# Rows leave the gated loop by plain stores, and sorted blocks are collected by indexed loads

**Trace summary.** How to read it: one execution, slowest core, us unless ns; L and a number is a source line. 1 busy time by engine, 2 the same in 40 slices (tenths; PEclk the granted TensorE clock), 3 DMA queues, 4 the chain that set the end, 5 groups by cost and what they waited for, 6 DMA issues and landing times.

```text
span 1453.6 us, 31426 instructions
## 1 busy us (share of the span) xinstructions
PE 1293.3 (89%) x10046; PEld 1041.9 (72%) x10047; DVE 816.9 (56%) x1739; ACT 762.6 (52%) x2905; POOL 495.9 (34%) x674
## 2 busy tenths in 40 slices
PE   6978689889889858888779999989989999998999
PEld 5754355455445447666668888879988888887999
DVE  3764365556456653333546655566664666566664
ACT  2324555565466563333566666574257666666432
POOL 2344665665566431112253233230011332332100
PEclk9999899999999779999889999999999999999999
DMA  6230000000000020001310000002001000000000
GB/s 231 79 113 25 5 12 1 12 11 4 8 11 11 8 112 30 29 29 30 90 30 5 5 4 7 0 1 96 0 0 63 5 5 4 4 4 1 9 22 29
DMA packets 21378, 41.58 MB, mean 29 GB/s; under 512 B 2928, under 2 KB 16368, under 8 KB 20592
## 3 DMA queue, kind: packets, MB, share of 16 engines
q1 hardware_dynamic: 18096, 34.01, 6.8%
q0 software_dynamic: 3200, 6.56, 1.8%
HBM read 34.01 MB, written 8.91 MB: 30 GB/s over the span
## 4 chain that ended last, share of the span: by engine, by line
PE 66%; POOL 9%; issue 8%; DVE 7%; ACT 5%; DMA 2%; SPq 1%; DVEq 0%; POOLq 0%; ACTq 0%
PE bank L1024 57%; PE bank L1037 9%; ACT p L1815 2%; DVE stats L1474 1%; POOL rstd L1994 1%; POOL xn L2009 1%; POOL p L2044 1%; POOL kv L2044 1%; DMA ctxT<-in_ctxT 1%; POOL x_all L2080 1%; DVE pT L1444 1%; DMA xn<-x_sorted 1%; DVE nmax L1562 1%; POOL o L2044 1%; POOL x_sorted L2071 1%
## 5 line engine op out<-in xcount | busy, mean ns | idle before, releaser
L1562 DVE TENSOR_REDUCE nmax<-bank 128x4 f32<-128x512 f32 x256 | 165.2, 683 | 138.8 <-PE bank L1024 138.2
L1815 ACT ACTIVATE p<-bank,nmax 128x128 f32<-128x128 f32 x512 | 180.5, 389 | 82.4 <-DVE nmax L1562 82.3
L1444 DVE COPY pT<-bank 128x512 f32<-128x512 f32 x256 | 165.0, 681 | 95.9 <-PE bank L1037 95.4
L2044 POOL TENSOR_TENSOR p<-p,rshare 128x512 f32<-128x512 f32 x128 | 132.1, 1052 | 219.5 <-DVE rshare L1569 219.4
L1024 PE MATMUL bank<-w_ff_rounded,hT_rounded 128*128 128x256 f32 x768 | 167.7, 286 | 4.2 <-ACT w_ff_rounded L1955 3.8
L1024 PE MATMUL bank<-kv,hT 64*128 64x128 f32 (+2 forms) x1280 | 148.6, 361 | 1.0 <-ACT p L1815 0.9
L1024 PEld LDWEIGHTS bank<-w_ff_rounded,hT_rounded 128*128 128x128 f32 x768 | 129.9, 194 | 5.4 <-issue 4.1
L1024 PE MATMUL bank<-pT,kv 128*32 128x128 f32 (+1 forms) x2048 | 117.0, 292 | 16.9 <-DVE pT L1444 7.2
L1024 PEld LDWEIGHTS bank<-pT,kv 128*32 128x32 f32 (+1 forms) x2048 | 82.0, 128 | 68.9 <-issue 35.2
L1815 ACT ACTIVATION_READ_ACCUMULATOR p<-bank,nmax 128x1 f32 x512 | 117.0, 228 | 0.0
L1024 PE MATMUL bank<-w_ff_rounded,o_rounded 128*128 128x256 f32 (+1 forms) x472 | 115.5, 290 | 0.6 <-issue 0.6
(11 more groups left out here) (213 smaller groups left out, 3334.5 us busy)
## 6 DMA issues: line engine op xcount, KB each, us to landing
ctxT<-in_ctxT SPq DMA_DIRECT2D x32, 128.0 KB, 2.4
w_att<-in_w2a SPq DMA_DIRECT2D x1, 3072.0 KB
w_att<-in_w3a SPq DMA_DIRECT2D x1, 3072.0 KB
w_ff<-in_w1b SPq DMA_DIRECT2D x4, 688.0 KB, 6.6
w_att<-in_w1a SPq DMA_DIRECT2D x1, 2304.0 KB
x_sorted<-in_x POOLq DMA_DIRECT2D x4, 576.0 KB, 11.5
xn<-x_sorted SPq DMA_DIRECT2D x18, 128.0 KB, 2.0
y_sorted<-o SPq DMA_DIRECT2D x18, 128.0 KB, 1.7
```

Source lines behind the costliest of these rows:

```text
L1444: dve.tensor_copy(dst, src).then_inc(sems[s[0], "copied"], 1)
L1562: dve.tensor_reduce(nmax[:, s[4], :], bank[:, :].rearrange("p (h t) -> p h t", h=QUAD), AX_X, ALU.max, negate=True).then_inc(sems[s[0], "m ...
L1815: t = act.activation(p[:, part], bank[:, part], ACT.Exp, bias=nmax[:, g, j:j + 1], accum_out=rsum[:, g, j:j + 1])
L2044: t = pool.tensor_tensor(p, p, rshare[:, g + n, :].unsqueeze(2).broadcast_to([P, QUAD, P]), ALU.mult)
```

**Starting point.**

| what | before |
|---|---|
| time, median of 3 | 1456.5 us (1454.38 to 1459.31) |
| profiled execution: its own time, its span | 1455.64 us, 1453.6 us |
| TensorE matmuls busy | 1293.3 us (89%) |
| VectorE, ScalarE, GpSimd busy | 816.9, 762.6, 495.9 us |
| granted TensorE clock, mean | 0.955 |
| indexed DMAs issued by GpSimd | 16 scatters, 16 returns |
| gated loop's turns, by the timeline | about 164 to 470 us |
| MLP loop, by the timeline | about 548 to 703 us |

**Computes.**

```
def expert_mask(tt):                        # which tokens are "v", the others are "l"
    vm = zeros(tt.shape, bool)
    vm[:, :-1] = (tt[:, :-1] == 1) & (tt[:, 1:] == 1)
    return vm
# self-attention with v_* or l_* weights by token, then cross-attention, then
h = rms_norm(x, ln_post_attn_w)
x = x + where(vm, (silu(h @ v_gate) * (h @ v_up)) @ v_down,
                  (silu(h @ l_gate) * (h @ l_up)) @ l_down)
```

**Patch.** Each half turn of the gated loop now ends with a plain store by SyncE of its two rows of the state to DRAM. The MLP's blocks are loaded by indexed DMAs that GpSimd issues, from a list of source rows that 32 matmuls of one-hot tables make; the tables come from VectorE at the entry of the gated loop, with the index arithmetic that GpSimd did there. GpSimd's MLP loop is unrolled and issues the next block's load after each block's statistics, and the first half's returns in its last turns. The 3 MB load of the next attention's weights moves behind the second turn's stores of the MLP. The statistics of the next block stand ahead of the first gate third in the MLP's body.

```diff
@@ gated_sides: the last slot
-                ([], of_v(("cv", v), ("cq", v)) + keys_c[1:], here(("cdense", u, 1), ("end", u), ("scatter", u)))]
+                ([], of_v(("cv", v), ("cq", v)) + keys_c[1:], here(("cdense", u, 1), ("end", u)))]
@@ steps_mlp1
-        return (of_v(("gu", v, 0)) + ahead(("norm_self", u)) + here(("hT", u, 0)) + of_v(("gu", v, 1))
+        return (ahead(("norm_self", u)) + of_v(("gu", v, 0)) + here(("hT", u, 0)) + of_v(("gu", v, 1))
                 + ahead(("scale_mlp", u)) + here(("hT", u, 1)) + ahead(("xT1", u)) + of_v(("gu", v, 2))
                 + here(("down", u)))
@@ Phase
+        if index == 2:
+            self.once += [("place", 0)] + [("load", u, it) for it in range(2) for u in range(UNITS)]
...
         if index == 3:
-            self.once += [("gather", b) for b in range(B)]
+            self.once += [("gather", b) for b in range(HALF_ROWS, B)]
@@ ORDER[2]: place.0 and load.0.0 at its head, load.1.0 behind nT.1,
@@           load.0.1 behind xT1.0, load.1.1 behind xT1.1, without the scatters
@@ ORDER[3]: without gather.0 to gather.7
@@ sync, gated loop (unrolled)
+            def store_x(it, u):
+                sp.wait_ge(*after(PHASES[1], it, ("end", u), "done"))
+                h, at = divmod(UNITS * ROWS * it + ROWS * u, HALF_ROWS)
+                sp.dma_start(x_rows[h][:, at:at + ROWS, :], x_all[:, rows(it, u), :]).then_inc(x_out[u], 16)
@@ sync, MLP
                     for u in range(UNITS):
-                        load_block(0, u)
-                    ended(PHASES[1])
-                    sp.dma_start(w_att[:, 0:W2A_COLS], dram["w2a"]).then_inc(weights_att, 16)
...
-                    load_block(1, A_)
+                        store_x(ITERS - 1, u)
                     for it in range(ph.iters):
-                        if it + 1 < ph.iters:
-                            load_block(it + 1, B_)
-                        store_block(it, A_)
-                        if it + 2 < ph.iters:
-                            load_block(it + 2, A_)
-                        store_block(it, B_)
+                        for u in range(UNITS):
+                            store_block(it, u)
+                        if it == 1:
+                            sp.dma_start(w_att[:, 0:W2A_COLS], dram["w2a"]).then_inc(weights_att, 16)
...
@@ tensor
+            def place_rows(ph, it, s, bank):
+                pe.wait_ge(indexed, INDEXED)
+                for h in range(HALVES):
+                    to = bank[:, h * BLOCKS:(h + 1) * BLOCKS]
+                    for b in range(HALF_ROWS):
+                        row_at = h * HALF_ROWS + b
+                        mm(to, lane_hot[:, row_at, :], block_hot[:, row_at, 0, :], b == 0, False)
+                        t = mm(to, lane_hot[:, row_at, :], block_hot[:, row_at, 1, :], False, b == HALF_ROWS - 1)
+                t.then_inc(setup_pe, 1)
@@ vector: index_rows, run at the entry of the gated loop, 16 operations in a chain, the largest of them
+                then(dve.tensor_tensor(lane_hot, to.unsqueeze(2).broadcast_to([P, B, P]),
+                                       lane.unsqueeze(1).broadcast_to([P, B, P]), ALU.is_equal))
...
@@ gpsimd
-            def scatter(ph, it, s, bank):
...
-                    pool.tensor_copy(dest_here[:, u, :], dest[:, rows(it, u)])
-                    pool.tensor_copy(staged[u], x_all[:, rows(it, u), :]).then_inc(staged_done, 1)
...
-                for b in range(ROWS):
-                    pool.indirect_dma_start(x_sorted, bass.IndirectOffsetOnAxis(to[b], 0), x_of[b], None)\
-                        .then_inc(scattered[u], 16)
+            def load_block(it, u):
+                k = UNITS * it + u
+                for w in range(UNITS):
+                    pool.wait_ge(x_out[w], STORES_OF_X * (k // BLOCKS + 1))
+                pool.wait_ge(*after(PHASES[2], 0, ("place", 0), "copied"))
+                if it == 0:
+                    pool.wait_ge(*after(PHASES[1], ITERS - 1, ("nT", u), "mm"))
                 else:
+                    pool.wait_ge(*after(PHASES[2], it - 1, ("xT1", u), "mm"))
+                pool.indirect_dma_start(x_block[u], None, x_rows[k // BLOCKS].rearrange("p b d -> (p b) d"),
+                                        bass.IndirectOffsetOnAxis(src[:, k:k + 1], 0)).then_inc(block_in[u], 16)
...
-            def index_rows():
...
+            RETURNS = {(6, A_): (0, 1), (6, B_): (2, 3), (7, A_): (4,), (7, B_): (5,), (8, A_): (6,), (8, B_): (7,)}
+            def norm_block(ph, it, s, bank):
+                u = s[1]
+                to_rstd(ph, it, s, bank)
+                if ph.index != 2 or it == 0:
+                    return
+                if it + 1 < ph.iters:
+                    load_block(it + 1, u)
+                for row_at in RETURNS.get((it, u), ()):
+                    gather_row(row_at)
@@ gpsimd, entry of phase 0: the prefill of the sorted rows is gone
-                        pool.dma_start(x_sorted[i * n:(i + 1) * n, :], x_rows[i * B * P // 4:i * B * P // 4 + n, :] if i < 3
-                                       else x_rows[B * P - n:B * P, :]).then_inc(scattered[i % UNITS], 16)
```

More of the change, by code:

```diff
@@ L99 @@
 BLOCKS = HALF_ROWS + 1
-SORTED = HALVES * BLOCKS * P
 TAIL_FROM = FF1 - P
@@ L364 @@
     "cv": "mm copied", "coT": "copied", "cdense": "mm", "xT1": "mm hi lo", "gu": "mm silu product", "hT": "mm hi lo",
-    "scatter": "", "mrow": "done", "ctx2": "near lo hi", "half": "done", "nT2_low": "",
+    "place": "copied", "mrow": "done", "ctx2": "near lo hi", "half": "done", "nT2_low": "",
     "down": "mm copied", "q2": "mm copied", "k2": "mm copied", "v2": "mm copied", "oT2": "mm hi lo", "oT2_low": "",
@@ L411, in __init__ @@
                      for late, kind in enumerate(kinds) if 0 <= i - late < len(self.once)]
+        if index == 2:
+            self.once += [("place", 0)] + [("load", u, it) for it in range(2) for u in range(UNITS)]
+            self.place["place", 0], self.of_kind["place"], self.after["place"] = 0, 0, 1
         if index == 3:
-            self.once += [("gather", b) for b in range(B)]
+            self.once += [("gather", b) for b in range(HALF_ROWS, B)]
         jobs = [s for s, _ in body if "mm" in EVENTS[s[0]]]
@@ L425, in __init__ @@
             of = {"gu": lambda s: s[2], "hT": lambda s: 3 + s[2], "xT1": lambda s: 5, "down": lambda s: 6 + s[1]}
-            self.bank = {s: of[s[0]](s) for s in jobs}
+            self.bank = {s: of[s[0]](s) for s in jobs} | {("place", 0): 5}
         if index in (3, 5):
@@ L477 @@
     2: """
-        mix.self.1.0.0 scores_cross.cross.0.0.0 turn.self.1.0.2 turn.self.1.0.3 scores_cross.cross.0.0.1
+        place.0 load.0.0 mix.self.1.0.0 scores_cross.cross.0.0.0 turn.self.1.0.2 turn.self.1.0.3 scores_cross.cross.0.0.1
         mix.self.1.0.1 share.self.1.1.2 ctx.1.0 turn.self.1.1.0 turn.self.1.1.1 scores_cross.cross.0.0.2
@@ L486 @@
         turn_cross.cross.0.1.0 turn_cross.cross.0.1.1 finish.experts.0 ck.1 spread_cross.1.0 nT.1
-        round.experts.3 split.experts.2 mix_cross.cross.0.1.0 turn_cross.cross.0.1.2 turn_cross.cross.0.1.3
+        load.1.0 round.experts.3 split.experts.2 mix_cross.cross.0.1.0 turn_cross.cross.0.1.2 turn_cross.cross.0.1.3
         cdense.0.0 cq.1 mix_cross.cross.0.1.1 half.0 finish.experts.1 round.experts.4 cv.1
@@ L490 @@
         split.experts.3 finish.experts.2 scores_cross.cross.1.0.3 cdense.0.1 round.experts.5 end.0
-        share_cross.cross.1.0.0 scatter.0 scores_cross.cross.1.1.0 split.experts.4 scores_cross.cross.1.1.1
+        share_cross.cross.1.0.0 scores_cross.cross.1.1.0 split.experts.4 scores_cross.cross.1.1.1
         share_cross.cross.1.0.2 turn_cross.cross.1.0.0 turn_cross.cross.1.0.1 finish.experts.3 norm_self.0
@@ L498 @@
         mix_cross.cross.1.1.0 finish.experts.8 split.experts.10 turn_cross.cross.1.1.2 turn_cross.cross.1.1.3
-        cdense.1.0 finish.experts.9 xT1.0 mix_cross.cross.1.1.1 half.1 finish.experts.10 coT.1.1 norm_self.1
-        gu.0.0 cdense.1.1 end.1 scatter.1 gu.0.1 scale_mlp.1 gu.0.2 xT1.1 round.experts.11 round.experts.12
+        cdense.1.0 finish.experts.9 xT1.0 load.0.1 mix_cross.cross.1.1.1 half.1 finish.experts.10 coT.1.1 norm_self.1
+        gu.0.0 cdense.1.1 end.1 gu.0.1 scale_mlp.1 gu.0.2 xT1.1 load.1.1 round.experts.11 round.experts.12
         split.experts.11 round.experts.13 split.experts.12 finish.experts.11 round.experts.14 split.experts.13
@@ L620, in build @@
         indexed = sem("indexed")
-        staged_done = sem("staged")
-        scattered = [sem(f"scattered{u}") for u in range(UNITS)]
+        x_out = [sem(f"x_out{u}") for u in range(UNITS)]
         block_in = [sem(f"block_in{u}") for u in range(UNITS)]
@@ L663, in build @@
         counts = sb("counts", [P, 2, B])
[L664 to L669, removed]
+        running = sb("running", [P, 2, HALVES, 2 * HALF_ROWS])
+        place = sb("place", [P, 2, B])
+        token_at = sb("token_at", [P, B])
+        block_at = sb("block_at", [P, BLOCKS + 1])
```

(161 more changed lines are left out.)

35 lines of the change are left out of this document (1 added, 34 removed).

**After the run.** The edit saved 4.1% of the run time.

| what | before | after |
|---|---|---|
| time, median | 1455.44 us (4 runs, 1451.51 to 1459.31) | 1395.33 us (4 runs, 1393.78 to 1396.65) |
| ratio | | 0.9587, 95% interval 0.9558 to 0.9615 |
| profiled execution: its own time, its span | 1455.64 us, 1453.6 us | 1395.01 us, 1393.2 us |

What follows compares the result with a forecast made beforehand. TensorE fills most of the gated loop, stopping for scaled rows from GpSimd; it also waits for blocks in the MLP. Terms 18 + 0 + 11 + 17 + 3 = 49 us off 1456.5 give 1407 us, range 1388 to 1434.

Steps and rivals of the forecast that it cites:

- The scatters in front of the scaling: Gated loop: five GpSimd scatters just before a scaling each make TensorE wait 3.7 us; 18 us come back.
- The index arithmetic: Ahead of the gated loop's longest wait: moved from GpSimd to VectorE, estimated 6 us there, 3 us gained.
- The 32 matmuls that make the list of source rows: On TensorE: cost some 3 us, cancelling the gain from moving the index arithmetic.
- The entry of the MLP: Second block's load queued behind the 3 MB weight load; moving that later returns 8 us, perhaps 3 us by better clock.
- The MLP loop: TensorE waits 21.7 us over 16 waits for scaled blocks; statistics ahead of the gate third give 17 us.
- The dropped prefill and the early returns: Prefill of the sorted rows dropped and first half's output returned early: together 3 us gained.
- The feared way to slower: MLP: GpSimd, waiting for transposes, delays other unit's statistics 2 us in 18 blocks; about 1492 us; slower 0.04.

**Why the prediction was right in its total, and which of its terms missed.**

The forecast was 1407 us (1388 to 1434), and the kernel takes 1395.33 us: the direction and the main mechanism held, but the term of the scatters was sized at less than half, and others were too large. That the total came so close is in part luck, as these misses cancel: the scatters and the dropped prefill gave some 22 and 4 us more than forecast, the MLP loop and its entry some 10 and 3 to 5 us less.

**The scatters in front of the scaling, 18 us forecast, about 40 us measured. This is the main cause of the result.** The forecast said that GpSimd's scatter delays the scaled rows, that TensorE waits 3.7 us for them in each of five half turns, and that these waits come back. The mechanism held: with nothing but the six scatters of the loop left out, the old kernel took 1416.0 in place of 1456.6 us, and with six small power operations, 4 us of GpSimd's time and no DMA, put in front of each scaling the new kernel took 1439.2 in place of 1395.3 us. The step that failed is "5 x 3.7 = 18 us": it counted the wait, a little short, and left out what follows it. 3.7 us is the mean over seven waits; the five behind scatters are 4.24 to 4.77 us. Behind the wait of 4.24 us the next four groups of matmuls ran at 1.2 GHz (granted clock 0.50) and took 6.82 us; without the wait they run at 2.4 GHz (1.00) and take 3.70 us. A half turn so gives 3.9 + 3.1 = 7.0 us. And there are six scatters: the one at the end of the loop's last turn delays GpSimd's next product in place of a scaling, TensorE waits 1.91 us for it, and the groups behind it run slow too (2.08 us at 474.32, 1.13 in the new kernel). The rows to see it were in the trace of the old kernel: its half turns have a mean granted clock of 0.93, and groups of eight transposes took 1.97 us behind the wait and 1.09 us elsewhere. The Trainium skill, on the page "TensorE: Matmul & The Clock Gate", section "What's actually happening", says that a gate lets either all pulses of the clock or half of them through, depending on how busy the array has been; the stretches at 0.50 and 1.00 agree.

**The index arithmetic, 3 us forecast, about nothing measured.** It was to take 6 us on VectorE in place of 8 us on GpSimd. TensorE's wait at that place was 9.31 us before, for the scaled rows, and is 9.49 us now, for VectorE's copies of the transposed scores, as the timelines of TensorE show. Before:

```profile
166.75 1.97 PE L1037 MATMUL bank<-consts,xn 128*128 128x128 f32 x8 [9.31 <-POOL xn L2009]
```

After:

```profile
158.67 1.08 PE L1030 MATMUL bank<-pT,kv 128*32 128x128 f32 x16 [9.49 <-DVE pT L1465]
```

The chain on VectorE lasts from 147.87 to 157.01 us, 9.1 us and not 6. The stretch around it, from unit B's scaling in the first turn to that in the second, takes 93.43 us in the new kernel and 93.79 us in the old one without the loop's scatters, so moving the arithmetic gave 0.4 us. The 32 matmuls that make the list of source rows, forecast at 3 us, took 0.96 us, with 1.15 us of idle time in front of them.

**The entry of the MLP, 8 us and 3 us by the clock forecast, some 6 to 8 us measured.** TensorE's wait for the late block (the third one; the forecast called it the second) fell from 7.9 to 1.4 us, 6.5 us, and the granted clock of the entry rose from 0.76 to 0.82. The stretch is 10.6 us shorter, but leaving out the loop's scatters alone made it 3.0 us shorter (81.55 in place of 84.58 us), which leaves 7.6 us; from the second block's transposes to the fourth's it is 24.25 in place of 17.79 us, 6.5 us. The reason given, that the weight load moved later, did not hold: put back at its old place with all else changed, it cost nothing (1393.6 against 1395.3 us). Of the 6.5 us, 2.6 come from the earlier statistics, as putting these back alone shows; the other 3.9 go with the block loads, which left SyncE's stream and queue, in which they stood behind the weight load, and start earlier. No run changed only that.

**The MLP loop, 17 us forecast, 6.4 us by the two traces and 7.2 us by undoing the order of the statistics alone.** The forecast took nearly the whole wait for the scaled block, 21.7 us, as recoverable. Statistics came earlier, and GpSimd now has its result at 524.33 us, well before it is used at 528.08; but the scaling itself still stands behind the next gate product in VectorE's stream, so 0.9 of each 1.4 us stayed. VectorE's timeline in the new kernel:

```profile
522.12 0.43 DVE L1536 BATCH_NORM_STATS2 stats<-xn 128x6 f32<-128x256 f32 x1
...
527.76 0.40 DVE L1621 TENSOR_TENSOR hT<-bank,hT 128x230 f32<-128x230 f32 x1 [0.35 <-ACT hT L1830]
528.08 0.34 DVE L1544 TENSOR_SCALAR xn<-xn,rstd 128x256 f32<-128x256 f32 x1
```

**The dropped prefill and the early returns, 3 us forecast.** The prefill alone is worth 6.6 us (1401.9 us with it put back): its 2.3 MB ran beside the second context load, which landed after 11.15 us in the chain of the old kernel and 6.43 us in the new one. The stretch behind the MLP loop, with the returns of its output, of which the first half's are now issued earlier, became 0.7 us shorter.

**The feared way to slower**, GpSimd waiting for a block's transposes and so delaying the other unit's statistics, did not come: GpSimd did wait for them, 62.1 us in 13 waits of the MLP loop, but its loads took 1.0 us each, and the statistics' result was ready in time.

**What to carry to other kernels.**

When a wait of the matmul engine is to be taken away, read the granted clock and the durations of the matmuls behind it: here a wait of 4 us cost 7 us. Look for long work in an in-order stream just ahead of the one small operation that another engine waits for, and move the work to an engine that nobody waits for; here it was the time in GpSimd's stream that cost, as the same loss came back with no byte moved. When statistics are moved earlier, follow the whole chain to its consumer, as the last operation of it may still stand behind something else.

**What the runs showed of the hardware that was not expected.**

Small operations of VectorE's chain of index arithmetic took over five times as long as others of their shape while GpSimd was at work. Timelines of the changed kernel, VectorE, from the operations in question:

```profile
148.03 0.17 DVE L1736 TENSOR_TENSOR place<-place,token_at 128x16 f32<-128x16 f32 x1
148.24 0.90 DVE L1737 TENSOR_TENSOR place<-counts,place 128x16 f32<-128x16 f32 x1
149.18 0.96 DVE L1738 TENSOR_TENSOR place<-place,vm 128x16 f32<-128x16 f32 x1
150.17 0.18 DVE L1739 TENSOR_TENSOR place<-place 128x16 f32<-128x16 f32 x1
150.38 1.90 DVE L1740 TENSOR_TENSOR w_ff<-place,block_at 128x160 f32<-128x160 f32 x1
```

and GpSimd in the same time:

```profile
148.04 2.07 POOL L2122 TENSOR_TENSOR kv<-kv,rshare 128x512 f32<-128x512 f32 x2 [1.56 <-DVE rshare L1590]
...
150.20 1.90 POOL L2087 TENSOR_TENSOR xn<-x_all,rstd_in 128x1024 f32 x1
```

The slow operations end about where one of GpSimd's ends: at 149.14 and 150.14, inside and at the end of the pair that ends at 150.11, and at 152.28 behind the scaling that ends at 152.10; the one at 150.17, between two of GpSimd's long operations, took 0.18 us. The Trainium skill, on the page "SBUF — State Buffer", section "Who interferes with whom", says that a VectorE instruction with two inputs in SBUF contends with a GpSimd instruction that reads SBUF, and that the second to start waits until the first is done; these rows agree with it. The kernel with six small power operations in front of each scaling moves GpSimd's scaling from 150.20 to 156.75 us, away from the last of the slow operations, which then runs beside the small power operations and takes 0.33 in place of 1.90 us:

```profile
151.02 0.33 DVE L1741 TENSOR_TENSOR w_ff<-place,block_at 128x160 f32<-128x160 f32 x1
```

There the delay is on GpSimd: one of its power operations, 0.69 us in the median of 36, starts behind VectorE's operation of 152.48 to 154.77 us and ends only at 155.32.

```profile
152.75 2.57 POOL L2087 TENSOR_TENSOR fill<-eps,minus_half 128x2 f32<-128x2 f32 x1
```
